# A 26-unit transformer stack: max subtraction and residual sums on TensorE, their copies on ScalarE, and a new order of calls

**Trace summary.** How to read it: one execution, slowest core, us unless ns; L and a number is a source line. 1 busy time by engine, 2 the same in 40 slices (tenths; PEclk the granted TensorE clock), 3 DMA queues, 4 the chain that set the end, 5 groups by cost and what they waited for, 6 DMA issues and landing times.

```text
span 683.0 us, 13902 instructions; the slowest of 8 cores (678.8 to 683.0 us)
## 1 busy us (share of the span) xinstructions
PE 525.1 (77%) x4828; PEld 349.8 (51%) x4828; DVE 525.4 (77%) x1419; ACT 406.8 (60%) x756; POOL 369.1 (54%) x471
## 2 busy tenths in 40 slices
PE   4667787878787877876967878877878787878755
PEld 3434564546455644643735445645645464546445
DVE  2368888888988898885253778988888889888962
ACT  1034866676676668665544556668666766766662
POOL 6156558546755765483030754765585567556640
PEclk9989999999999999997979899999999999999987
DMA  8501022021111120110201111120220211100000
GB/s 246 175 0 62 3 69 88 1 95 62 61 35 63 63 93 3 62 63 0 96 0 62 45 51 63 64 94 2 74 84 1 96 62 62 33 1 2 0 5 5
DMA packets 6117, 36.74 MB, mean 54 GB/s; under 512 B 672, under 2 KB 928, under 8 KB 2592
## 3 DMA queue, kind: packets, MB, share of 16 engines
q1 hardware_dynamic: 6048, 35.86, 15.2%
HBM read 35.73 MB, written 0.13 MB: 53 GB/s over the span
## 4 chain that ended last, share of the span: by engine, by line
DVE 40%; PE 24%; POOL 17%; issue 13%; ACT 4%; DMA 2%; POOLq 0%; DVEq 0%; SPq 0%; ACTq 0%
POOL dense L1189 5%; DVE turned L945 5%; PE sc L458 5%; POOL rot L1202 4%; POOL pr L1176 4%; POOL rot L1211 4%; PE mm L523 3%; PE pj L406 3%; DVE mx L954 3%; DVE xn L1016 3%; DVE sc L961 2%; PE pv L523 2%; PE tp L432 2%; DVE ssq L900 2%; PE pv L365 2%
## 5 line engine op out<-in xcount | busy, mean ns | idle before, releaser
L1176 POOL TENSOR_TENSOR pr<-pr,rs 128x512 f32<-128x512 f32 x52 | 53.3, 1042 | 201.5 <-DVE rs L982 201.5
L406 PE MATMUL pj<-attn_w,x_in 128*128 128x512 f32 x192 | 106.3, 657 | 57.4 <-DVE turned L945 32.3
L1202 POOL TENSOR_TENSOR rot<-turned 128x512 f32<-128x512 f32 x96 | 121.0, 1270 | 32.8 <-DVE turned L945 30.8
L945 DVE TENSOR_TENSOR turned<-pj,tabs 128x1024 f32<-128x1024 f32 x96 | 116.9, 1218 | 7.1 <-ACT sq L666 4.9
L1211 POOL TENSOR_TENSOR rot<-rot,rn 128x512 f32<-128x512 f32 x96 | 99.1, 1042 | 39.8 <-PE tp L432 31.5
L1189 POOL COPY dense<-prT 32x256 f32<-32x256 f32 x208 | 81.7, 393 | 16.3 <-issue 4.0
L406 PEld LDWEIGHTS pj<-attn_w,x_in 128*128 128x128 f32 x192 | 32.1, 197 | 114.0 <-DVE turned L945 58.0
L666 ACT ACTIVATE sq<-pj 128x512 f32<-128x512 f32 x96 | 57.4, 598 | 54.8 <-PE pj L406 53.6
L432 PE MATMUL tp<-early_sb,rot 128*128 128x128 f32 x416 | 65.6, 282 | 17.7 <-POOL rot L1211 16.5
L689 ACT ACTIVATE kT<-tp 64x512 f32<-64x512 f32 x104 | 61.6, 592 | 16.8 <-PE tp L432 15.6
L709 ACT ACTIVATE dense<-prT 32x256 f32<-32x256 f32 x156 | 64.6, 414 | 8.5 <-DVE prT L990 6.7
(11 more groups left out here) (155 smaller groups left out, 961.7 us busy)
## 6 DMA issues: line engine op xcount, KB each, us to landing
attn_w<-attn_w SPq DMA_DIRECT2D x26, 1024.0 KB, 5.8
ffn_w<-ffn_w SPq DMA_DIRECT2D x12, 533.0 KB, 3.9
late_sb<-late SPq DMA_DIRECT2D x1, 1547.5 KB, 10.3
early_sb<-early SPq DMA_DIRECT2D x1, 321.0 KB, 4.0
out<-out_sb SPq DMA_DIRECT2D x2, 64.0 KB, 1.6
```

Of the source, the lines that this page charges most:

```text
L406: pe.matmul(pj[j % 2][:, :], x, w_qk(layer)[:, j * 512:(j + 1) * 512], start=True, stop=True).then_inc(pj_filled, 1)
L945: dve.tensor_tensor(turned[:, j, :, :].rearrange("p k (h c) -> p k h c", c=DH), by_head(pj[j % 2][:, :]).unsqueeze(1).to_broadcast([128, 2 ...
L1176: pool.tensor_tensor(p, p, rs[:, b * HALF:(b + 1) * HALF].unsqueeze(2).to_broadcast([128, HALF, CTX]), ALU.mult).then_inc(p_normed[b], 1)
L1202: pool.tensor_tensor(dst, by_cos, by_sin[:, :, ::-1, :], ALU.add).then_inc(added, 1)
```

**Old kernel.**

- median of the runs: 684.94 us
- the profiled execution, its time: 684.74 us
- its span (slowest core, core 3): 683.0 us
- spans of the eight cores: 678.8 to 683.0 us
- granted TensorE clock, by core: 0.961 to 0.972
- VectorE busy: 525.4 us (77%)
- TensorE matmul busy: 525.1 us (77%)
- ScalarE busy: 406.8 us (60%)
- GpSimd busy: 369.1 us (54%)
- chain that ended last, by engine: DVE 40%, PE 24%, POOL 17%, issue 13%, ACT 4%

**Computes.**

```python
def attn_layer(x, Wqkv, qs, ksc, Wo):          # H = 16 heads of 64, windows of 32
    q, k, v = split(x @ Wqkv, 3)
    q, k = l2norm(q) * qs, l2norm(k) * ksc
    q = q * cos * scale + rotate_half(q) * sin * scale
    k = k * cos / scale + rotate_half(k) * sin / scale
    return local_attention(q, k, v) @ Wo       # softmax over 64 keys: own window and the one before

def ffn_layer(x, g, bln, W1, b1, W2, b2):
    xn = layernorm(x) * g + bln
    a, gate = split(xn @ W1 + b1, 2)
    return a * gelu(gate) @ W2 + b2

def ffn_stack(x):
    for i in range(6):
        x = attn_layer(shift_tokens(x), ...) + x
        x = ffn_layer(shift_tokens(x), ...) + x
    return x

x = x + linear_attention(layernorm(x))
x = x + ffn_stack(layernorm(x))
x = x + gated_window_attention(layernorm(x))   # B
x = x + ffn_stack(layernorm(x))                # same weights again
```

**Change tried.** TensorE subtracts the maximum: a product with a negative identity adds minus the maximum, broadcast over the 64 keys of each head, to the scores in PSUM. The residuals are added by products with the identity into the bank of the output projection or of the FFN's output, half of the features at a time, since the halves are shifted differently; ScalarE writes the sums out. The scaled norm goes to PSUM instead of the SBUF tile `xh`. VectorE keeps the residual of the B units. The calls of TensorE, ScalarE and VectorE get a new order. GpSimd's order around the loop is the same, with the step's cut at another place.

```diff
+            def add_to_y(x, t):
+                for r, xr in zip((slice(0, 64), slice(64, 128)), halves(x, t)):
+                    pe.matmul(mm_y[r], ident[r, r], xr, start=True, stop=False, skip_group_check=True)
...
+            def scores_less_max(n, b):                      # tensor
+                pe.wait_ge(sc_max, 2 * n + b + 1)
+                m = mx[:, b * HALF:(b + 1) * HALF].unsqueeze(2).to_broadcast([128, HALF, CTX])
+                pe.matmul(sc[b][:, :].rearrange("p (h c) -> p h c", c=CTX), less, m, start=False, stop=True,
+                          skip_group_check=True).then_inc(sc_less, 1)
...
+                    if is_ffn(m):                           # in out_proj, b == 0
+                        add_to_y(x_in, m % TILES)
-                    last = pe.matmul(mm_y, w_o(layer)[:, c, :], oT[:, c, :], start=(c == 0), stop=(c == HP - 1),
+                    last = pe.matmul(mm_y, w_o(layer)[:, c, :], oT[:, c, :], start=(c == 0 and not is_ffn(m)),
...
                 pe.wait_ge(gelu_done, NCH * (f + 1))        # in ffn_out
+                add_to_y(x_mid, m % TILES)
...
             for step in STEPS:                              # tensor
+                scores_mask(step - 1, 1)
+                mid_centre(step - 2)
+                transpose_qk(step - 1, 1)
+                project_v(step - 1, 0)
+                mid_var(step - 2)
+                scores_mask(step - 1, 0)
+                transpose_qk(step - 1, 2)
+                project_v(step - 1, 1)
+                mid_spread(step - 2)
+                scores(step - 1, 0)
+                ffn_hidden(step - 2, 1)
+                transpose_qk(step - 1, 3)
+                scores_less_max(step - 1, 0)
+                ffn_hidden(step - 2, 0)
+                scores(step - 1, 1)
+                ffn_out(step - 2)
+                between_stacks(step - 2, 0)
                 between_stacks(step - 2, 1)
+                scores_less_max(step - 1, 1)
                 between_stacks(step - 2, 2)
                 between_stacks(step - 2, 3)
                 between_stacks(step - 2, 4)
                 project_qk(step, 0)
                 project_qk(step, 1)
                 project_qk(step, 2)
+                values(step - 1, 0)
                 between_stacks(step - 2, 5)
-                values(step - 1, 0)
                 project_qk(step, 3)
                 values(step - 1, 1)
                 out_proj(step - 1, 0)
                 out_proj(step - 1, 1)
-                project_v(step, 0)
-                mid_centre(step - 1)
                 transpose_qk(step, 0)
-                mid_var(step - 1)
-                transpose_qk(step, 1)
-                scores_mask(step, 0)
-                transpose_qk(step, 2)
-                scores_mask(step, 1)
-                mid_spread(step - 1)
-                scores(step, 0)
-                ffn_hidden(step - 1, 1)
-                transpose_qk(step, 3)
-                ffn_hidden(step - 1, 0)
-                scores(step, 1)
-                ffn_out(step - 1)
-                project_v(step, 1)
-                between_stacks(step - 1, 0)
...
+            def set_mid(m):                                 # scalar
+                f = ffn_unit(m)
+                act.wait_ge(wo_done, m + 1)
+                if f:
+                    act.wait_ge(cen_filled, CENTRED_AT[("ffn", FFN_UNITS[f - 1])] + 1)
+                for dst, y in zip(halves(x_mid, m % TILES), both(mm_y)):
+                    act.activation(dst, y, ACT.Copy).then_inc(mid_set, 1)
...
+            def set_next(m):
+                t, l, f = m % TILES, ffn_layer(m), ffn_unit(m)
+                done = stack_done if m in LAST_OF_F1 or m in LAST_OF_F2 else in_set
+                act.wait_ge(y_done, f + 1)
+                if t == 0:
+                    act.wait_ge(pj_filled, PJ * (m + 2))
+                for dst, y, b in zip(halves(x_in, t), both(mm_y), both(b2)):
+                    act.activation(dst, y, ACT.Identity, bias=b[:, l:l + 1]).then_inc(done, 1)
...
             for step in STEPS:                              # scalar, the new order whole
+                drain_qk(step - 2, 3)
+                gelu(step - 3, 2)
+                exps(step - 2, 0)
+                set_next(step - 3)
+                between_stacks(step - 3, 0)
+                exps(step - 2, 1)
+                take_squares(step - 1, 0)
+                take_squares(step - 1, 1)
+                between_stacks(step - 3, 1)
+                place_before(step - 2, 0)
+                take_squares(step - 1, 2)
+                take_qk(step - 1, 0)
+                place_before(step - 2, 1)
+                take_squares(step - 1, 3)
+                outputs(step - 2, 0)
+                take_qk(step - 1, 1)
+                take_qk(step - 1, 2)
+                outputs(step - 2, 1)
+                set_mid(step - 2)
+                between_stacks(step - 3, 2)
+                drain_qk(step - 1, 0)
+                mid_squares(step - 2)
+                take_qk(step - 1, 3)
+                drain_qk(step - 1, 1)
+                drain_qk(step - 1, 2)
+                take_v(step - 1, 0)
+                gelu(step - 2, 0)
                 take_v(step - 1, 1)
+                gelu(step - 2, 1)
...
-            def scores_less_max(n, b):                      # vector
-                dve.wait_ge(sc_max, 2 * n + b + 1)
-                m = mx[:, b * HALF:(b + 1) * HALF].unsqueeze(2).to_broadcast([128, HALF, CTX])
-                dve.tensor_tensor(by_head(sc[b][:, :]), by_head(sc[b][:, :]), m,
-                                  ALU.subtract).then_inc(sc_less, 1)
...
-                for dst, x, y in zip(halves(x_mid, t), halves(x_in, t), both(mm_y)):
-                    dve.tensor_tensor(dst, x, y, ALU.add).then_inc(mid_set, 1)
...
-                dve.scalar_tensor_tensor(out=xh[:, :], in0=cen[:, :], scalar=ln_g[:, l:l + 1], in1=pv_spread,
+                dve.scalar_tensor_tensor(out=pv_spread, in0=cen[:, :], scalar=ln_g[:, l:l + 1], in1=pv_spread,
...
-                dve.tensor_scalar(xn[:, :], xh[:, :], ln_b[:, l:l + 1], None, ALU.add).then_inc(xn_done, 1)
+                dve.tensor_scalar(xn[:, :], pv_spread, ln_b[:, l:l + 1], None, ALU.add).then_inc(xn_done, 1)
...
-            def add_ffn(m):
...
-                for dst, y, x, b in zip(halves(x_in, t), both(mm_y), halves(x_mid, t), both(b2)):
-                    dve.scalar_tensor_tensor(out=dst, in0=y, scalar=b[:, l:l + 1], in1=x, op0=ALU.add,
-                                             op1=ALU.add).then_inc(done, 1)
...
             for step in STEPS:                              # vector, the new order; the between-stack calls left out
+                qk_root(step - 1, 0)
+                sum_squares(step - 1, 3)
+                turn(step - 1, 2)
+                qk_root(step - 1, 1)
                 turn(step - 1, 3)
+                mid_root(step - 2, 0)
+                mid_root(step - 2, 1)
                 mid_root(step - 2, 2)
                 mid_root(step - 2, 3)
+                add_attention(step - 2)
                 mid_root(step - 2, 4)
                 mid_root(step - 2, 5)
                 mid_keep(step - 2)
                 ffn_scale(step - 2)
                 ffn_offset(step - 2)
                 scores_max(step - 1, 0)
-                scores_less_max(step - 1, 0)
                 ffn_gated(step - 2, 0)
                 ffn_gated(step - 2, 1)
                 ffn_gated(step - 2, 2)
                 scores_max(step - 1, 1)
-                scores_less_max(step - 1, 1)
                 weight_sums(step - 1, 0)
-                add_ffn(step - 2)
                 invert_sums(step - 1, 0)
                 weight_sums(step - 1, 1)
                 invert_sums(step - 1, 1)
                 transpose_weights(step - 1, 0)
                 turn(step, 0)
                 transpose_weights(step - 1, 1)
+                turn(step, 1)
                 sum_squares(step, 0)
-                turn(step, 1)
                 sum_squares(step, 1)
-                qk_root(step, 0)
                 sum_squares(step, 2)
-                sum_squares(step, 3)
-                turn(step, 2)
-                add_attention(step - 1)
-                qk_root(step, 1)
-                mid_root(step - 1, 0)
```

More of the change, by code:

```diff
@@ L117, in layout @@
     return where, at
-EARLY, EARLY_COLS = layout([("x", T), ("centre", D), ("mean", 1), ("ident", 128), ("spread", 128), ("eps", 1)])
+EARLY, EARLY_COLS = layout([("x", T), ("centre", D), ("mean", 1), ("ident", 128), ("less", 128), ("spread", 128), ("eps", 1)])
 LATE, LATE_COLS = layout([
@@ L159, in build @@
         xT, centre, meanw = (early_at(x) for x in ("x", "centre", "mean"))
-        ident, spreader, eps = (early_at(x) for x in ("ident", "spread", "eps"))
+        ident, less, spreader, eps = (early_at(x) for x in ("ident", "less", "spread", "eps"))
         a_wq, a_wk, a_wv = (late_at(x) for x in ("a_wq", "a_wk", "a_wv"))
@@ L215, in build @@
         rstd = sb("rstd", [128, 1])
```

(84 more changed lines are left out.)

**Predicted.** The prediction took VectorE to set most of the 23.3 us unit; of about 3.2 us a unit taken off it, about 0.35 us would arrive, times 26 about 9 us, giving 676 us, range 658 to 691 us.

**Effect.** New time over old: 0.9744, so faster.

The changed kernel takes 667.62 us (median of four runs, 667.23 to 668.22) against 685.15 us of the kernel before in the same runs: ratio 0.9744, 95% interval 0.9727 to 0.9761, 17.5 us faster.

What follows compares the result with a forecast made beforehand.

Steps and rivals of the forecast that it cites:

- VectorE sets the loop, and the way off it pays only in part: Loop of 26 units, about 23.3 us each: about 3.2 us a unit leaves VectorE, about 0.35 us reaches the next transpose.
- the subtraction brings little: Two 0.70 us subtractions leave VectorE; the first lay before a 0.85 us hidden-product wait, the second's path waits on TensorE.
- the term of 0.45 us: Ahead of the gate product: offset ends about 0.85 us earlier, first scores hold the gate back, some 0.45 us arrives.
- what comes back behind it: After the second maximum: FFN output, subtraction (0.62), residual write (0.7), exponential (0.60) before second sum; query drain behind value drain, gelu.
- the offset: Norm's offset on VectorE: an estimated 0.45 us saved, as it took 0.80 us where the like-sized scaling took 0.35.
- The way to the other side: TensorE, 77% busy, runs calls in order; 0.5 of its 2.4 us a unit lengthening the loop gives about 698 us; slower 0.25.

**Why the prediction had the right sign and half of the size.**

**What the runs show as the cause.** Within the new order of calls and with the subtraction on TensorE, the gain of 17.5 us comes from taking the residual sums off VectorE, and mostly from the attention's: with that one alone put back on VectorE the kernel took 681.3 us (13.6 us more), with the FFN's alone 670.7 us (3.1 more), with both 684.8 us, the time of the kernel before. The attention's residual, two adds of 0.3 us, stood in the one stretch, from the weight transposes to the norm's offset, in which VectorE has no long wait, so putting it back lengthened each unit by 0.65 us. What a part is worth depends on what else is moved: with the same operations moved in the old order the kernel took 703.3 us, and with the new order and nothing moved 701.3 us; from there the subtraction's move with the norm's tile brought 16.4 us and the residuals' move the other 17.2.

**Right: VectorE sets the loop, and the way off it pays only in part.** 3.2 us a unit were to go and 0.35 us to reach the end. VectorE's busy time fell by 70.9 us, 2.7 us for each of the 26 units (the units of the gated window attention keep their residual on VectorE), and 0.79 us a unit reached the end.

**Right: the subtraction brings little.** The prediction said that the first one lay before a wait and that the second would be given back behind the FFN's output. With the subtraction put back on VectorE the kernel took 665.6 us, 2.0 us less than with it on TensorE. That holds only with the residuals off VectorE: with both of them on it, in the new order, the kernel took 684.8 us with the subtraction on TensorE and 701.3 us with it on VectorE. These two differ in the norm's tile too, which left the stretch ahead of the FFN's gate product at 15.90 us in both. The prediction didn't see that the moves depend on each other. The prediction also priced it wrongly: it took 0.62 us for one 128x512 product, which is the mean of one record in the profile, and this fp32 product has two. The pair takes 1.02 us in the timeline, and with 0.44 us for each pair of half-height residual products TensorE's new calls are 2.9 us long a unit instead of 2.4; as they overlap with their neighbours, its busy time rose by 50.7 us in all.

**Wrong: the term of 0.45 us.** The prediction let the norm's offset end 0.85 us earlier (it ended 1.11 us earlier in the unit) and then said that the first scores, behind the norm's broadcast, "hold the gate product back, so some 0.45 us arrives". That took the scores as fixed. In the trace the FFN's gate product starts 1.09 us earlier in the unit (15.06 us behind the transpose of the softmax weights, before 16.15). The scores came forward by 0.67 us themselves, since what they wait for, the query root and the norm's broadcast, stood on VectorE behind the very residual that was taken away: with that residual alone put back a unit is 0.65 us longer, and the scores end 15.8 us behind the transpose, as they did before, instead of 15.13. Only the rest, 0.42 us, is what the prediction counted: the end of the 0.35 us for which TensorE waited on the offset. So the term that failed is the forward step of the scores, 0 instead of 0.67 us a unit.

**Too small: what comes back behind it.** From the gate product to the next transpose of the weights 7.20 us became 7.50: the subtraction of 1.02 us and the FFN's residual product stand on TensorE, which has no idle time there, and VectorE waits 0.98 us for the second exponential. With the subtraction put back on VectorE this stretch took 7.22 us. The prediction had given back 0.1 us of its 0.45. The two corrections, 0.64 us more and 0.20 less, turn 0.35 us a unit into 0.79; they have opposite signs, so the second hid a part of the first.

**Right in size, but without its cause: the offset.** The prediction counted 0.45 us for the norm's offset, which took 0.80 us and takes 0.35. Before, it ran from 189.16 to 189.96 us and GpSimd's product from 188.83 to 189.87: the offset ended 0.09 us after the product. With the new order and nothing moved, so with the SBUF tile kept, it began 0.80 us into GpSimd's product, ended 0.08 us after it, and has a median of 312 ns. By the Trainium skill, "SBUF — State Buffer", section "Who interferes with whom", a VectorE instruction in its two-port mode and a GpSimd instruction exclude each other, and the later one waits until the first has ended; these two ends, 0.09 and 0.08 us after GpSimd's, agree. The Trainium skill, "VectorE: DVE Perf Modes", section "Why PSUM operands drop a tier", says that an operand in PSUM rules that mode out. With its source in PSUM the offset took 351 to 352 ns in all 24 cases, longer than the 286 ns that the SBUF form took at best. With the moved operations in the old order, the PSUM form ran from 192.91 to 193.26 us wholly inside a product of GpSimd (192.58 to 193.62) and took its 0.35 us: the source in PSUM alone ends the wait. In the changed kernel GpSimd's product ended at 184.39 us and the offset began at 184.40, so there the new timing may have sufficed as well. That tile was not put back by itself; in the new order with the residuals on VectorE, the stretch that the offset ends was 15.90 us with either tile.

**The way to the other side.** The prediction gave 698 us if 0.5 us a unit were lost to TensorE's order. That didn't come with the change as it is, but with the same operations in the old order 703.3 us were measured, a mean unit of 23.92 us against 23.35. TensorE's order was only the first link there: the first tile's write of the layer input waited 2.53 us on ScalarE for a value projection that stood behind the FFN's output and the subtraction on TensorE, and the second exponential stood behind that write. The new order has both value projections ahead of the scores.

**Why the order alone costs.** On ScalarE it puts a value drain and a gelu ahead of the last query drain, a drain being the copy of a result out of PSUM. With the subtraction on VectorE, TensorE then waited 0.59 us for that drain; with it on TensorE, the subtraction fills the wait. With the residuals on VectorE the stretch ahead of the gate product was 15.90 us, hardly shorter than the 16.15 us before. The regular unit, 0.35 us longer, accounts for less than half of the 16.6 us that the order alone cost; 3.4 us were two units in which TensorE's granted clock fell to 0.59 over 4 us and four products took 3.6 us instead of 2.0, and 4.4 us lay in the middle of the program. What each single call of the order brings was not separated.

**What to carry to other kernels.**

Price an operation by where it stands, not by its engine's busy share: of 3.2 us taken off VectorE the 0.6 us in the stretch without waits brought three quarters of the gain, and the 1.4 us beside waits brought none once the residuals were gone. Before you let another instruction cap the gain, look at what that one waits for: if it hangs on the same stretch, it moves forward too. A move between engines and a new order of calls can each be a loss alone (here 2.5% and 2.2%) and a gain together, so test them together before dropping either. And a part that brings nothing when it is taken out last (the subtraction: 2.0 us lost by having it) can bring much where the others are missing (16.4 us together with the norm's tile), so say what else was in the kernel when you give its worth.

**What the runs showed of the hardware.**

An fp32 product of 128x512 is two records on TensorE, 1.02 us together in the timeline; a group's mean of 598 to 657 ns is of one record. The offset from SBUF ended 0.09 us after GpSimd's product in the kernel before, and 0.08 us after it with the new order alone (193.09 against 193.01 us), although it had started at another point of it (0.80 and 0.32 us long): its length was set by the other engine's instruction. With its source in PSUM it took 0.35 us in the middle of such a product.
